# Third layer's attention scores taken for all four 32-row strips at once, with every engine's order redrawn

## The chip, the cores and the metric

The kernel runs on the 8 cores of one Trainium2 chip. Each core works on its own 4 of the 32 batches and holds all the weights; the cores do not talk to each other. The metric is device time in microseconds (us) of the slowest core, less is better. "TensorE" is PE in the profile, "VectorE" DVE, "ScalarE" ACT, "GpSimd" POOL.

## What is computed

Four blocks in a row on x of 32 x 128 x 128, all in float32. Cut to what matters here, the third block is:

```
ada = c @ W_ada + b_ada                      # shifts, scales, gates
h = layernorm(x) * (1 + scale1) + shift1
Q, K, V = h @ Wq + bq, h @ Wk + bk, h @ Wv + bv      # 16 heads of width 8
scores = einsum('bqhd,bkhd->bhqk', Q, K) / sqrt(8)
attn_out = softmax(scores) @ V                       # 128 x 128 for each of 16 heads
x = x + gate1 * (attn_out @ Wo + bo)
x = x + gate2 * (gelu(h2 @ W1 + b1) @ W2 + b2)       # h2: the second norm
```

The first block is the same kind with 16 heads of width 64, the second has one head of width 128, the fourth is a graph attention of 16 heads over the first 20 nodes with a mask, in two directions, which ends in `x + relu(...)`.

## The kernel before

**Groups and streams.** `SIZES = (1, 1, 1, 1)`: each of a core's four batches is a group of its own, g = 0 to 3. A group passes through four streams of steps: the front (first block's attention, letters A to D for the groups 0 to 3), the mid (its MLP and the second block, J to M), the back (the third block, S to V) and the end (the fourth block, b, c, d, f). Two more letters, s and e, stand for the setup and for the edge labels of the fourth block.

**What sets the order.** `ORDERS` holds for each of the engines PE, DVE, ACT and POOL a string of letters: one letter is one step of that stream, and `weave` issues the steps' instructions on that engine in that order. Nothing is scheduled while the program runs: each engine executes its own string from left to right and waits at semaphores. `BANK_OF` deals one of the 8 PSUM banks to each result in the order in which TensorE's steps begin them. The DMA queue's order is written out apart and is the same throughout.

**The third block's attention** (`back_steps`, and the `back` functions of each engine). The 16 heads of a batch are four strips of 32 rows (four heads of width 8 each), u = 0 to 3. GpSimd makes `km`, the keys spread over the heads of a strip (L713). A strip's scores are 512 columns, one whole PSUM bank ("A", u), written by two matmuls of 256 columns with 32 rows (L1071); in the trace each float32 matmul is two MATMUL instructions, a transpose one. Per strip, VectorE takes the row maximum (L1381), ScalarE takes four exponentials of 128 x 128 with their sums (L850, ACTIVATE and ACTIVATION_READ_ACCUMULATOR), TensorE turns the four results (L1079, steps T2 and T2'), ScalarE copies them out (L856). When all four strips are there, step V2 multiplies by V (L1089), then `o2`, `y2`, the norm, the MLP (L950, L955) and the result `x3T` (L1430) follow.

Before, a batch's scores are two steps: S2 with k = 0 takes the strips 0 and 1, S2 with k = 1 the strips 2 and 3. The steps follow as S2(0), E2(0), S2(1), T2(0), T2'(0), E2(1), T2(1), T2'(1), V2.

**The end** of a group goes: `sum3`, `self3` (L920; VectorE L1443, L1449), `qk3` (L920, L1119; VectorE L1333, L1457; GpSimd L736), `u3` five times (scores L1134, mask L1472 and L1476, maximum L1479, GpSimd L749, exponentials L890, sums L1484, L1486, GpSimd L753, turns L1144, copies L893, product L1151), then `y3` (L914, L897) and the store.

## Time and profile before

| | |
|---|---|
| time, median of 3 runs | 170.07 us (169.96 to 170.47) |
| time of the profiled execution | 170.23 us |
| span of its slowest core (core 5) | 168.5 us |
| spans of the 8 cores | 166.4 to 168.5 us |
| busy TensorE / VectorE / ScalarE / GpSimd | 154.6 / 128.2 / 119.2 / 65.4 us |
| instructions | 4314 |

The span runs from the first to the last instruction of the core. The profiled execution's time is 1.7 us above its slowest span, and 0.16 us above the median of the runs. All rows further down are of core 5 unless a row names another one. Busy time of TensorE holds weight loads apart (PEld); both overlap.

### The profile page before, as it was taken

Reading aid. Unit: us, or ns where it says so; the run is one execution under the profiler, and the core shown is the slowest. Engines: PE = TensorE matmul, PEld = TensorE weight load, DVE = VectorE, ACT = ScalarE, POOL = GpSimd, SP = SyncE. Lnnn points to the kernel's source line nnn. Section 1 sums busy time; section 2 is a strip of 40 time slices with the busy share of each in tenths; the row PEclk is TensorE's granted clock in tenths of the full one; section 3 lists DMA queues with packets and bytes.
Section 4 is the critical chain, followed back from the end, with each engine's and each line's share of the span. In section 5 each row is a group of like instructions: output and inputs, shape, how many; then the busy total and the mean of one; then the engine's idle time right before and its main releaser. Section 6 shows DMA issues by size and latency. Waiting matters only on the chain.

```text
span 168.5 us, 4314 instructions; the slowest of 8 cores (166.4 to 168.5 us)
## 1 busy us (share of the span) xinstructions
PE 154.6 (92%) x1416; PEld 130.0 (77%) x1416; DVE 128.2 (76%) x490; ACT 119.2 (71%) x442; POOL 65.4 (39%) x126
## 2 busy tenths in 40 slices
PE   5799999999999999999998987889899897996893
PEld 4599999879989988789886765678677786884571
DVE  0558776778989999877889687576878769899951
ACT  3606897999568689843389899759799987731642
POOL 1112523789417156423242421521411315437820
PEclk9999999999999999999999999999999999998555
DMA  2989996300000000000000000000000000000002
GB/s 60 240 240 315 227 283 212 120 0 4 0 4 2 2 2 4 0 4 0 0 0 2 4 2 0 4 0 4 0 0 0 4 2 2 4 0 0 0 4 62
DMA packets 6461, 7.63 MB, mean 45 GB/s; under 512 B 547, under 2 KB 5464, under 8 KB 6440
## 3 DMA queue, kind: packets, MB, share of 16 engines
q1 hardware_dynamic: 5952, 7.07, 14.8%
q10 hardware_dynamic: 488, 0.29, 0.8%
q8 instruction: 12, 0.20, 0.5%
q14 instruction: 9, 0.07, 0.1%
HBM read 7.09 MB, written 0.26 MB: 44 GB/s over the span
## 4 chain that ended last, share of the span: by engine, by line
PE 65%; DVE 15%; issue 6%; POOL 5%; ACT 5%; DMA 2%; SPq 0%; DVEq 0%; POOLq 0%
PE bank L936 9%; PE bank L988 6%; PE bank L950 6%; PE bank L980 5%; PE bank L1003 5%; PE bank L1014 4%; PE bank L997 4%; PE bank L914 4%; PE bank L920 3%; PE bank L1079 3%; PE bank L1071 3%; ACT space L850 2%; DMA cond_raw<-in_cond 2%; PE bank L1144 2%; PE bank L955 2%
## 5 line engine op out<-in xcount | busy, mean ns | idle before, releaser
L638 POOL TENSOR_TENSOR rstd<-veps,half 128x1 f32<-128x1 f32 x24 | 13.2, 551 | 44.2 <-DVE veps L1238 32.2
L686 POOL TENSOR_TENSOR space<-space,frinv 128x256 f32<-128x256 f32 x32 | 19.3, 613 | 17.5 <-DVE frinv L1278 17.3
L796 ACT ACTIVATE space<-bank,fnegmax 128x128 f32<-128x128 f32 x64 | 22.8, 380 | 2.5 <-DVE fnegmax L1273 2.2
L850 ACT ACTIVATE space<-bank,negmax 128x128 f32<-128x128 f32 x64 | 22.7, 397 | 0.3 <-DVE negmax L1381 0.2
L821 ACT ACTIVATE mhid<-bank,col 128x128 f32<-128x128 f32 x48 | 14.3, 368 | 7.0 <-PE bank L950 6.7
L936 PE MATMUL bank<-mhT,w_qkv 128*128 128x128 f32 x128 | 17.7, 288 | 0.2 <-DVE mhT L1251 0.2
L936 PEld LDWEIGHTS bank<-mhT,w_qkv 128*128 128x128 f32 x128 | 16.4, 203 | 0.9 <-DVE mhT L1251 0.6
L802 ACT ACTIVATE space<-bank 128x256 f32<-128x256 f32 x32 | 11.2, 393 | 6.3 <-PE bank L997 6.3
L850 ACT ACTIVATION_READ_ACCUMULATOR space<-bank,negmax 128x1 f32 x64 | 15.2, 238 | 0.0
L950 PE MATMUL bank<-mhT,w_up 128*128 128x128 f32 x96 | 14.4, 280 | 0.5 <-DVE mhT L1251 0.5
L1273 DVE TENSOR_REDUCE fnegmax<-bank 128x2 f32<-128x256 f32 x32 | 11.6, 416 | 3.6 <-PE bank L988 3.6
L796 ACT ACTIVATION_READ_ACCUMULATOR space<-bank,fnegmax 128x1 f32 x64 | 14.0, 219 | 0.0
L950 PEld LDWEIGHTS bank<-mhT,w_up 128*128 128x128 f32 x96 | 12.3, 192 | 1.3 <-DVE mhT L1251 1.1
L1381 DVE TENSOR_REDUCE negmax<-bank 128x4 f32<-128x512 f32 x16 | 10.3, 684 | 3.5 <-PE bank L1071 3.5
L914 PE MATMUL bank<-ident,mz 128*128 128x128 f32 x36 | 10.7, 302 | 2.1 <-DVE mz L1246 1.3
L1251 DVE TENSOR_SCALAR mhT<-bank,mod 128x128 f32<-128x128 f32 x24 | 9.6, 402 | 2.0 <-PE bank L914 1.6
L807 ACT ACTIVATE space<-bank 128x256 f32<-128x256 f32 x16 | 5.9, 389 | 7.0 <-PE bank L936 7.0
L988 PE MATMUL bank<-space 64*128 64x128 f32 x128 | 10.4, 291 | 0.0
L980 PE MATMUL bank<-w_qkv,mhT 128*128 128x128 f32 x64 | 10.1, 295 | 0.0
L997 PE MATMUL bank<-ident,space 128*128 128x128 f32 x64 | 10.1, 273 | 0.0
L980 PEld LDWEIGHTS bank<-w_qkv,mhT 128*128 128x128 f32 x64 | 8.5, 201 | 1.6 <-issue 0.8
L856 ACT ACTIVATE space<-bank 128x512 f32<-128x512 f32 x16 | 9.6, 632 | 0.0
(181 smaller groups left out, 404.3 us busy)
## 6 DMA issues: line engine op xcount, KB each, us to landing
w_mod<-in_w_mod SPq DMA_DIRECT2D x1, 896.0 KB, 16.8
w_qkv<-in_w_qkv SPq DMA_DIRECT2D x1, 768.0 KB, 9.1
w_up<-in_w_up SPq DMA_DIRECT2D x1, 768.0 KB, 8.1
w_down<-in_w_down SPq DMA_DIRECT2D x1, 768.0 KB, 11.0
w_out<-in_L_cond_W_out SPq DMA_DIRECT2D x1, 512.0 KB, 14.3
w_l<-in_w_l SPq DMA_DIRECT2D x2, 256.0 KB, 8.6
w_raw<-in_w SPq DMA_DIRECT2D x1, 512.0 KB, 6.9
adj<-in_mask_BxSxSx_ik SPq DMA_DIRECT2D x1, 440.0 KB
```

The costliest lines, as they stand in the source:

```text
L638: pool.tensor_tensor(w[g].rstd[:, stat, 0:n], w[g].veps[:, stat, 0:n], half[:, 0:n], ALU.pow).then_inc(rstd_ready.of(g), 1)
L686: pool.tensor_tensor(p, p, wide(w[g].frinv[:, u, :], D), ALU.mult).then_inc(fnormed.of(g), 1)
L796: ins = act.activation(w[g].fprobs[:, u % NP, b, :], P.bank(("S", u))[:, tok(b)], ACT.Exp, bias=w[g].fnegmax[:, u, b:b + 1], accum_out=w[g ...
L821: act.activation(part.hid[:, c, 0:P.t], P.result(f"f{l}_{c}"), ACT.Gelu, bias=col[:, b1 + c:b1 + c + 1]).then_inc(P.free_sem(f"f{l}_{c}"), 1)
L850: ins = act.activation(w[g].probs[:, u % NP, i, :], P.bank(("A", u))[:, tok(i)], ACT.Exp, bias=w[g].negmax[:, u, i:i + 1], accum_out=w[g]. ...
L914: ins = pe.transpose(P.bank(result)[:, tok(b)], src[:, b, :] if len(src.shape) == 3 else src[:, tok(b)], ident[:, :])
L936: ins = pe.matmul(P.bank(result)[:, tok(j * P.n, P.n)], w_qkv[:, c * P.together + j, weights, :], w[P.g].fhT[:, 0:P.t], start=True, stop=True)
L950: pe.matmul(P.result(result), w_up[:, l, tok(c)], part.hT[:, 0:P.t], start=True, stop=True).then_inc(P.full_sem(result), 1)
L980: ins = pe.matmul(P.bank(f"v_{c}")[:, tok(j * P.n + b)], w[g].fhT[:, tok(b)], w_qkv[:, c * P.together + j, 2, :], start=True, stop=True)
L988: ins = pe.matmul(P.bank(("S", 2 * c + r))[:, tok(b)], w[g].fq[rows, c % 2, tok(b)], w[g].fk[rows, c % 2, tok(b)], start=True, stop=True)
L997: ins = pe.transpose(P.bank(("T", u))[:, tok(b)], w[g].fprobs[:, u % NP, b, :], ident[:, :])
L1273: dve.tensor_reduce(w[g].fnegmax[:, u, :], P.bank(("S", u))[:, 0:TH].rearrange("p (b k) -> p b k", b=PAIR), AX.X, ALU.max, negate=True).th ...
```

## The change

`back_steps` no longer has pairs of strips: one step S2 writes the scores of all four strips into four banks, in the order u = 0, 1, 2, 3 for the first 256 columns and again for the second. Its row maxima are spread: strips 0 and 1 in VectorE's S2, strips 2 and 3 in E2(0) and E2(1). Each T2 step now turns one strip, and an exponential step E2 stands ahead of each T2 but the last. With these steps `ORDERS` and `BANK_OF` are other strings from the first letters on; how many instructions of each kind there are is unchanged. Of the tables one line is shown, the code is whole but for renamed indices on GpSimd.

```diff
-def back_steps(size):
+def back_steps():
     steps = norm_steps(4) + [Step("kq2", 0, ["k2", "q2"], ["k2", "q2"]), Step("v2", 0, ["v2"], ["v2"])]
-    for s in range(2 * size + 1):
-        for what, lag in (("S2", 0), ("T2", 1), ("T2'", 1), ("E2", 0)):
-            w = s - lag
-            if not 0 <= w < 2 * size:
-                continue
-            begins, ends = {"S2": ([("A", 2 * w), ("A", 2 * w + 1)], [("A", 2 * w)]),
-                            "E2": ([], [("A", 2 * w + 1)]),
-                            "T2": ([("T", 2 * w)], [("T", 2 * w)]),
-                            "T2'": ([("T", 2 * w + 1)], [("T", 2 * w + 1)])}[what]
-            steps.append(Step(what, w, begins, ends))
-        if s >= 2 and s % 2 == 0:
-            b = s // 2 - 1
-            steps.append(Step("V2", b, [f"a2_{b}"], [f"a2_{b}"]))
+    steps.append(Step("S2", 0, [("A", u) for u in range(S4)], [("A", 0)]))
+    for u in range(S4):
+        if u + 1 < S4:
+            steps.append(Step("E2", u, [], [("A", u + 1)]))
+        steps.append(Step("T2", u, [("T", u)], [("T", u)]))
+    steps.append(Step("V2", 0, ["a2_0"], ["a2_0"]))
...
-        "VSSTLLUTSSTVUbUUbTVTTUUUTUbTVbVTUUVbTTTUUUTVTVUTVTUVTUUTfUTfcfUUcfUbUfUUcdbdcdcdbdffcfdcdcdbfcd"
+        "MSSUSMTMUTSSMTMTSSTTVVUVTbVVUTbUTUVTbcVUcVVUbVVcUbVcVUUcVUVbVdVdbdVbVVVdVVdVVcffffbfddcdcffcdff"
...
                     elif what == "S2":
-                        exps(2 * k)
+                        exps(0)
                     elif what == "E2":
-                        exps(2 * k + 1)
+                        exps(k + 1)
                     elif what == "T2":
-                        probs_out(2 * k)
-                    elif what == "T2'":
-                        probs_out(2 * k + 1)
+                        probs_out(k)
...
                     elif what == "S2":
-                        b = k // 2
-                        if k % 2 == 0:
-                            pe.wait_ge(*km_ready.nth(g, b))
-                        banks_free(P, drained=["q2"] if k == 0 else [], empty=[("A", u) for u in (2 * k, 2 * k + 1)])
+                        pe.wait_ge(*km_ready.nth(g, 0))
+                        banks_free(P, drained=["q2"], empty=[("A", u) for u in range(S4)])
                         for n in range(2):
-                            for u in (2 * k, 2 * k + 1):
-                                ins = pe.matmul(P.bank(("A", u))[:, tok(2 * n, 2)], w[g].qk[strip(u), 0, tok(b)],
-                                                flat(w[g].km[strip(u), b % 2, 2 * n:2 * n + 2, :]), start=True, stop=True)
+                            for u in range(S4):
+                                ins = pe.matmul(P.bank(("A", u))[:, tok(2 * n, 2)], w[g].qk[strip(u), 0, tok(0)],
+                                                flat(w[g].km[strip(u), 0, 2 * n:2 * n + 2, :]), start=True, stop=True)
...
                     elif what == "S2":
-                        row_max(2 * k)
-                        row_max(2 * k + 1)
-                    elif what == "T2'" and k % 2 == 1:
-                        b = k // 2
-                        dve.wait_ge(*P.drained(("A", 2 * k + 1)))
+                        row_max(0)
+                        row_max(1)
+                    elif what == "E2" and k < 2:
+                        row_max(k + 2)
+                    elif what == "T2" and k == S4 - 1:
+                        b = 0
+                        dve.wait_ge(*P.drained(("A", k)))
```

**Where instructions move.** In these rows `_0` to `_3` is the group, and line numbers above about L700 are 14 to 18 lower in the changed file (L1071 is L1053 there, L1079 is L1061, L1089 is L1071).

TensorE at the first scores of the third block. Before, it is group 0, the strips 0 and 1 alone, then other groups' MLP and norm, and then the strips 2 and 3:

```order
L1071 MATMUL bank6<-km_0,qk_0 128x256
L1071 MATMUL bank3<-km_0,qk_0 128x256
L1071 MATMUL bank6<-km_0,qk_0 128x256
L1071 MATMUL bank3<-km_0,qk_0 128x256
L928 MATMUL bank1<-w_down,mhid_3 128x128 x4
L955 MATMUL bank4<-mhid_2,w_down 128x128 x4
L914 MATMUL bank5<-ident,mz_1 128x128
L1071 MATMUL bank7<-km_0,qk_0 128x256
L1071 MATMUL bank2<-km_0,qk_0 128x256
L1071 MATMUL bank7<-km_0,qk_0 128x256
```

Now it is group 1, and all four strips in four banks:

```order
L1053 MATMUL bank5<-km_1,qk_1 128x256
L1053 MATMUL bank7<-km_1,qk_1 128x256
L1053 MATMUL bank0<-km_1,qk_1 128x256
L1053 MATMUL bank6<-km_1,qk_1 128x256
L1053 MATMUL bank5<-km_1,qk_1 128x256
L1053 MATMUL bank7<-km_1,qk_1 128x256
L1053 MATMUL bank0<-km_1,qk_1 128x256
L1053 MATMUL bank6<-km_1,qk_1 128x256
L898 MATMUL bank4<-ident,mz_0 128x128
L912 MATMUL bank3<-w_down,mhid_2 128x128 x4
```

The two matmuls of each strip stood two apart before and stand four apart now. Ahead of these rows stand 752 TensorE instructions of the trace before, and 783 in the changed order.

ScalarE from the first exponentials of the third block on (`space_g,rsum_g` the exponentials, L850 before and L836 now; `space_g<-bank 128x512` the copies, L856 and L842). Before:

```order
L850 ACTIVATE space_0,rsum_0<-bank6,negmax_0 128x128 x4
L850 ACTIVATE space_0,rsum_0<-bank3,negmax_0 128x128 x4
L850 ACTIVATE space_0,rsum_0<-bank7,negmax_0 128x128 x4
L826 ACTIVATE mhid_1<-bank1,col 128x128
L856 ACTIVATE space_0<-bank4 128x512
L826 ACTIVATE qk_3<-bank6,col 128x128
L856 ACTIVATE space_0<-bank5 128x512
L850 ACTIVATE space_0,rsum_0<-bank2,negmax_0 128x128 x4
L856 ACTIVATE space_0<-bank4 128x512
L826 ACTIVATE mhid_2<-bank5,col 128x128
L838 ACTIVATE mhid_1,msums_1<-bank6,msums_1 128x128
L850 ACTIVATE space_3,rsum_3<-bank3,negmax_3 128x128 x4
```

Now:

```order
L836 ACTIVATE space_1,rsum_1<-bank5,negmax_1 128x128 x4
L812 ACTIVATE qk_0<-bank1,col 128x128
L836 ACTIVATE space_1,rsum_1<-bank7,negmax_1 128x128 x4
L842 ACTIVATE space_1<-bank5 128x512
L836 ACTIVATE space_1,rsum_1<-bank0,negmax_1 128x128 x4
L836 ACTIVATE space_0,rsum_0<-bank2,negmax_0 128x128 x4
L836 ACTIVATE space_0,rsum_0<-bank3,negmax_0 128x128 x4
L842 ACTIVATE space_0<-bank2 128x512
L836 ACTIVATE space_0,rsum_0<-bank4,negmax_0 128x128 x4
L842 ACTIVATE space_0<-bank5 128x512
L836 ACTIVATE space_0,rsum_0<-bank7,negmax_0 128x128 x4
L812 ACTIVATE qk_2<-bank0,col 128x128
```

Before, 8 strips' exponentials (groups 0 and 3) stand in a row, then 17 smaller ACTIVATEs, 12 of them gelus, then the 8 of groups 1 and 2. Now 12 strips (groups 1, 0, 2) stand in a row, with 10 copies and 7 small ACTIVATEs among them, and the 4 of group 3 come later.

VectorE in the end stage of the group that comes last, from `sT` on (L1449 before, L1433 now). Before, that is group 2:

```order
L1449 SCALAR_TENSOR_TENSOR sT_2<-bank3,col,q3_2 128x128
L1484 TENSOR_REDUCE rsum3_3<-space_3 128x16
L1486 RECIPROCAL rinv3_3<-rsum3_3 128x16
L1464 TENSOR_TENSOR vb3_1<-bank6,blk3 80x256
L1472 TENSOR_TENSOR bank1<-bank1,keep 128x160
L1472 TENSOR_TENSOR bank0<-bank0,keep 128x160
L1476 TENSOR_TENSOR space_1<-bank1,nbias 128x160
L1476 TENSOR_TENSOR space_1<-bank0,nbias 128x160
L1479 TENSOR_REDUCE nmax3_1<-space_1 128x16
L1333 TENSOR_SCALAR q3_2<-bank5,col 128x128
L1333 TENSOR_SCALAR q3_2<-bank2,col 128x128
L1457 TENSOR_SCALAR k3_2<-bank7,col 128x20 x2
```

Now it is group 3:

```order
L1433 SCALAR_TENSOR_TENSOR sT_3<-bank6,col,q3_3 128x128
L1468 TENSOR_REDUCE rsum3_2<-space_2 128x16
L1470 RECIPROCAL rinv3_2<-rsum3_2 128x16
L1315 TENSOR_SCALAR q3_3<-bank1,col 128x128
L1315 TENSOR_SCALAR q3_3<-bank0,col 128x128
L1441 TENSOR_SCALAR k3_3<-bank3,col 128x20 x2
L1474 SCALAR_TENSOR_TENSOR q3_0<-bank5,bout3,sT_0 128x128
L1476 SCALAR_TENSOR_TENSOR q3_0<-q3_0,x3T_0 128x128
L1448 TENSOR_TENSOR vb3_3<-bank2,blk3 80x256
L1456 TENSOR_TENSOR bank4<-bank4,keep 128x160
L1456 TENSOR_TENSOR bank7<-bank7,keep 128x160
```

Before, eight instructions of the groups 3 and 1 stand between `sT_2` and `q3_2` and `k3_2` (sums of group 3, then `vb3_1`, mask and maximum of group 1). Now two of group 2 do, and group 3's own mask follows at once but for the two of group 0's result. In all, 145 TensorE and 53 VectorE instructions stand behind the last group's x3T in the trace before; in the changed order it is 102 and 33.

## Rows read from the trace of the kernel before

**Rows 1.** The page: span, busy times, and TensorE in 40 slices with its granted clock

```profile
span 168.5 us, 4314 instructions; the slowest of 8 cores (166.4 to 168.5 us)
PE 154.6 (92%) x1416; PEld 130.0 (77%) x1416; DVE 128.2 (76%) x490; ACT 119.2 (71%) x442; POOL 65.4 (39%) x126
...
PE   5799999999999999999998987889899897996893
...
PEclk9999999999999999999999999999999999998555
```

**Rows 2.** Stretches: length; busy us (x) of PE, PEld, DVE, ACT, POOL; PEclk; DMA

```profile
8.00:80.00 72.00, 71.83 (x690) 64.41 (x690) 59.03 (x232) 51.33 (x209) 33.58 (x62) 1.00 0.29 84
88.00:104.00 16.00, 14.15 (x126) 10.73 (x124) 12.69 (x49) 15.30 (x75) 4.67 (x9) 1.00 0.01 2
88.00:112.00 24.00, 20.43 (x198) 16.06 (x196) 17.87 (x73) 21.11 (x93) 7.53 (x15) 1.00 0.01 2
112.00:147.20 35.20, 32.71 (x309) 26.91 (x307) 27.86 (x98) 30.39 (x105) 10.48 (x20) 1.00 0.01 2
147.20:168.40 21.20, 16.43 (x145) 11.57 (x144) 15.07 (x53) 7.41 (x17) 9.34 (x17) 0.68 0.04 13
```

**Rows 3.** Timeline of TensorE at group 0's first two strips: start, length

```profile
85.74 1.13 PE L1071 MATMUL bank<-km,qk 32*128 32x256 f32 x8
```

**Rows 4.** Groups of TensorE's matmuls that use strips: busy us together, mean ns of one

```profile
L1071 PE MATMUL bank<-km,qk 32*128 32x256 f32 x64 | 9.1, 400 | 0.0
L1134 PE MATMUL bank<-kbd,q 32*128 32x80 f32 x64 | 5.6, 296 | 2.0 <-POOL kbd L736 1.9
L1089 PE MATMUL bank<-space,vm 128*32 128x128 f32 x128 | 4.3, 276 | 0.0
```

**Rows 5.** The chain of work in 96 to 104 us: start, length, what

```profile
96.48 0.70 DVE negmax L1381
...
98.71 0.35 ACT mhid L838 x2
...
99.23 1.39 ACT space L850 x8
100.62 0.49 ACT space L856
```

**Rows 6.** Group 2's V2 on the chain, and the stretch up to its x3T

```profile
134.05 1.01 PE bank L1089 x32
...
134.00:147.20 13.20, 12.02 (x125) 10.65 (x124) 10.78 (x40) 10.46 (x22) 5.21 (x11) 1.00 0.01 4
```

**Rows 7.** Timeline of the last group's end stage, 146.9 to 152.7 us

```profile
146.89 0.34 DVE L1430 SCALAR_TENSOR_TENSOR x3T<-bank,mod,qk 128x128 f32<-128x128 f32 x1
...
148.28 0.39 PE L920 MATMUL bank<-x3T,w 128*128 128x128 f32 x2
...
149.14 0.26 DVE L1449 SCALAR_TENSOR_TENSOR sT<-bank,col,q 128x128 f32<-128x128 f32 x1
...
150.18 0.52 PE L1119 MATMUL bank<-sT,w 128*128 128x20 f32 x4
150.27 0.55 DVE L1472 TENSOR_TENSOR bank<-bank,keep 128x160 f32<-128x160 f32 x2
...
151.38 0.49 DVE L1479 TENSOR_REDUCE nmax<-space 128x16 f32<-128x320 f32 x1
151.78 0.60 DVE L1333 TENSOR_SCALAR q<-bank,col 128x128 f32<-128x128 f32 x2
152.30 0.38 DVE L1457 TENSOR_SCALAR k<-bank,col 128x20 f32<-128x20 f32 x2
```

**Rows 8.** The last copy out, and two cores' spans with their mean granted clock

```profile
165.98 0.28 ACT L897 ACTIVATE x<-bank 128x128 f32<-128x128 f32 x1 [0.15 <-PE bank L914]
...
core 2: 166.4 us, clock 0.985
...
core 5: 168.5 us, clock 0.960
```

56 lines of the change are left out of this document (26 added, 30 removed).

## The prediction, written before the changed kernel was run

> **What bounds the kernel now.** I read the page first. TensorE is busy for 154.6 of 168.5 us, the other engines for 128.2 or less, and its row of tenths shows where it is not full: the start, a dip after the middle, and the end [rows 1]. The view by stretches sizes this [rows 2]. From 8 to 80 us TensorE is busy for 71.83 of 72 us: the fronts and most of the mids are bound by TensorE, and no order of the same work can be quicker there. From 88 to 112 us it is busy for 20.43 of 24.0 us while ScalarE is busy for 21.11, in the first 16 of them for 15.30. This is where the first two groups' exponentials of the third block run: ScalarE is the bound, and TensorE, which issues in order, stands at a turn whose exponentials aren't there. From 112 to 147.2 us both have gaps (32.71 and 30.39 of 35.2). Behind 147.2 us, where the last group's x3T is written, TensorE has 145 instructions left and a granted clock of 0.68 on the mean, that is, mostly its lower level of 1.2 GHz: the slices after 154 us read 5 [rows 1, 2]. The timeline shows why this part takes 19 us [rows 7]: one group's chain of small steps, with VectorE behind on other groups' masks. Group 2's k3 matmuls end at 150.18 + 0.52 = 150.70 us, and VectorE gets to them at 152.30 us, after mask, addition and maximum of another group. The last copy out ends at 166.26 us [rows 8].
>
> So there are three regimes: TensorE, then ScalarE, then a chain.
>
> **The change, part by part.** The sum is made against the span, 168.5 us. Its execution took 170.23 us, 0.16 above the median of 170.07 us; I apply the difference to the median.
>
> *Up to the first scores of the third block.* 783 TensorE instructions stand ahead of them now, 752 before, both with all the fronts, in a stretch bound by TensorE. The letters differ (three groups together and the fourth late, where two and two were), the price of an instruction does not: 31 x 71.83 / 690 = 3.2 us come earlier and are missing later, 0 in sum. The first scores then start at 85.7 + 3.2 = 89 us [rows 2, 3]. If a group now waits in its mid, the other groups' front covers it, as the 71.83 of 72 us show for the order before [rows 2]; without that cover it would cost what 88 to 112 us shows, 3.6 us. I keep +3 for the range.
>
> *The scores themselves.* Two strips take 8 instructions in 1.13 us [rows 3], and over the kernel 9.1 us for 64, 0.142 us each [rows 4]. No row shows four strips of 32 rows at once. The nearest is L1089, where four column strips of 128 columns run: 4.3 us for 128, 0.034 us each; for 256 columns twice that, 0.068 us, so 16 instructions in 1.1 us. The lower bound of the gain is none (strips overlap by twos only: L1134, small strips by twos, 5.6 / 64 = 0.088 us for 80 columns [rows 4]). I take 1.1 us per batch instead of 2.27, as strips in different rows and banks have nothing in common but the queue: a gain of 1.1 us per batch in TensorE's time, 4.5 us if all four counted. The Trainium skill (TensorE: Matmul & The Clock Gate, "Why this matters for your kernels") has four tiles of 32 rows at 3.07 times the rate of one. By it and the pair's time the step would be 1.13 x 4 / 3.07 = 1.5 us, an estimate, and the gain 0.8 us per batch.
>
> *Three batches' attention in a row.* Here three of these four gains go. ScalarE now has 12 strips before the next table load, with 10 copies and 7 small ACTIVATEs: 12 x 1.39 + 10 x 0.49 + 7 x 0.3 = 23.7 us [rows 5]. At the rate of 88 to 104 us, 15.30 of 16, that is 24.8 us, and 1.3 us ahead of it for the first bank's two halves and its maximum (0.70 us) [rows 2, 5]: 26.1 us. TensorE's work in the same part of its order is 219 instructions: 48 of L1071 at 0.142 (6.8 us), 64 of L1089 at 0.034 (2.2 us) and 107 others. Those cost (20.43 - 24 x 0.142 - 64 x 0.034) / 110 = 0.135 us each between 88 and 112 us, so 14.4 us. Together 23.4 us at the old price, about 20 at the new. TensorE is not the bound. Before, this regime cost 24.0 - 20.43 = 3.6 us over its work, so 23.4 and 3.6, 27.0 us. Difference: -0.9 us. Bounds: ScalarE as full as in the whole of 88 to 112 us (21.11 of 24) gives 26.9 and 1.3, 28.2 us, +1.2; ScalarE without any gap gives 23.7 us, -3.3. Queued behind a waiting turn are the projections and MLP parts of the other groups, which every group's chain needs later.
>
> *The fourth batch's scores* stand alone, with MLPs and end stages around them: the gain of 1.1 us counts, 0 at worst.
>
> *Work moved ahead of the last x3T.* Behind it 145 instructions stood, now 102: 43 are done earlier. They are end-stage ones. L1134 costs 0.088 us, L1089's kind 0.034 us at full clock [rows 4]; the mean behind 147.2 us, at the lower clock, is 16.43 / 145 = 0.113 us [rows 2]. So 1.5 to 4.9 us; I take 0.072 us each, 3.1 us. TensorE has gaps of 2.5 us from 112 to 147.2 us, which can take some of it: +2.3 us.
>
> *From the last group's V2 to its x3T.* Before, 13.2 us with TensorE busy for 12.02, V2's own 1.01 in it [rows 6]. It is a chain too: projection, norm, MLP. Now 83 instructions fill it where 93 did (125 less V2's 32), and 8 to 9 us of work, so TensorE idles more if the chain keeps its length. Between 0 and +2.6 us, I take +0.8.
>
> *The end.* The last group's chain has less in its way: VectorE has 33 instructions behind x3T, not 53, and between sT and k3 two of another group, not eight. What rows 7 show as late goes: k3's 1.6 us, and 0.4 us ahead of sT (its matmul ends at 148.67, sT starts at 149.14). At VectorE's mean of 15.07 / 53 = 0.28 us [rows 2] the 20 fewer would be 5.7 us at most; I take -2.7 us, between 2.0 and 5.7 and near the lower, since much of VectorE's work runs while the chain is on GpSimd or ScalarE. The low clock stays: TensorE still idles between these steps.
>
> Sum: -0.9 - 1.1 + 2.3 + 0.8 - 2.7 = -1.6 us. Span 166.9 us, time 170.07 - 1.6 = **168.5 us**.
>
> **Rivals.**
>
> *A: ScalarE and the banks, slower.* Four banks are filled at once and emptied one strip at a time, 1.39 us each [rows 5], so the last of them is held for over 5 us. With two groups in that state all 8 banks are gone, and TensorE stands. For it: 12 strips stand in a row and ScalarE already limits 88 to 112 us. Against: the third batch's scores stand behind most turns of the first two. It decides if the stretch from the first scores of the third block to the end of the twelfth strip's exponentials takes over 27.0 + 0.7 + 0.5 = 28.2 us, as the other terms make -0.7 us and 0.5 us can be told from nothing. With 30.6 us (TensorE's 3.6 us of gaps of before doubled, on 27.0) the sum is -0.7 + 3.6 = +2.9: 173.0 us; at the threshold it is 170.6. Between them, nearer to the threshold: 171.4 us. The Trainium skill (TensorEngine Tiling, "PSUM Bottleneck") says the same in general: tiling quickens TensorE, not the emptying of PSUM, and the copy can then be the bound. The trace bears it out as far as ScalarE's 15.30 of 16 us go. Chance 0.20.
>
> *B: The clock.* Before, the granted clock fell only at the end, though TensorE idled for 3.6 us in 24 [rows 1, 2]. If deeper gaps make it fall in the third block for some 10 us, the instructions there cost up to twice their time: +5 us, 173 us. Between cores the clock at the end alone makes 2.1 us (166.4 and 168.5 [rows 8]). Chance 0.05.
>
> *C: Moved, not removed.* Strips don't overlap by fours, or their gain falls into waits, and the end gains what the moved work costs (+2.3 + 0.8 - 2.7 = +0.4 us, and the middle -0.5): 170.0 us. Chance 0.13.
>
> *D: The gaps take the moved work* and the end is near its bound: 2.5 us of gaps in 112 to 147.2 us take 3.1 us but for 0.6, and the end gains 3.2 instead of 2.7: -0.9 - 1.1 + 0.6 + 0 - 3.2 = -4.6: 165.5 us. Chance 0.17.
>
> **How the numbers follow.** The forecast has 0.45, A 0.20, D 0.17, C 0.13, B 0.05. A difference of 0.3%, 0.5 us, is about what a measurement can tell here from none. Faster: D and most of the forecast, 0.58. The same: C and the forecast's edge, 0.16. Slower: A, B and a rest, 0.26. The forecast's own range is 167.0 to 169.9 us. The range of 8 in 10 leaves out the outer halves of D and of A, and B: 165.5 to 171.9 us.
>
> **What would show it.** In the changed profile: the four-strip scores as 16 instructions in about 1.1 us, not 2.1 (the overlap); TensorE full up to the first of them, at about 90 us; then ScalarE at 95% of about 25 us with TensorE idle for 4 us or more in it; the last x3T between 147 and 149 us, no earlier than before; and from there to the last copy 16 to 17 us, not 19. I am wrong if TensorE has gaps before 88 us (the redrawn order starves it), if the last x3T comes after 150 us, or if the end is as long as before because another group's chain, or GpSimd, holds it.

## The result: 0.8% slower, 171.48 us against 170.04 us

The changed kernel took 171.48 us (median of 8 runs, 170.43 to 172.01), the kernel before 170.04 us (169.55 to 170.47): a ratio of 1.0084, interval 1.0064 to 1.0105. 168.5 us had been forecast. Run three times more, on three chips, it gave 1.0097 [1.0065, 1.0128], 1.0043 [1.0017, 1.0070] and 1.0108 [1.0070, 1.0146]. Some executions are longer on a whole die at a lower granted clock; the ratios leave them out, the medians further down do not.

The page of the profiled execution (172.01 us), which answers to [rows 1]:

```profile
span 170.3 us, 4319 instructions; the slowest of 8 cores (166.8 to 170.3 us)
PE 153.3 (90%) x1416; PEld 129.5 (76%) x1416; DVE 128.9 (76%) x490; ACT 119.2 (70%) x442; POOL 65.4 (38%) x126
...
PE   6899999999999999999998878879998998976582
...
PEclk9999999999999999999999985899999999999955
```

TensorE's row of tenths reads 7 in two slices of its dip after the middle (one before), and the granted clock has a dip of its own before the end. The list of cores, which answers to [rows 8], shows that not all have it:

```profile
core 0: 169.7 us, clock 0.979
...
core 2: 167.6 us, clock 0.968
core 3: 167.7 us, clock 0.959
core 4: 170.3 us, clock 0.956
...
core 7: 166.8 us, clock 0.987
```

Core 7 ends at 166.8 us, where the slowest core was forecast (166.9), and core 4 is 3.5 us behind it. The cores of the kernel before lie 2.1 us apart. The stretches of core 7, on which the clock fell nowhere before the end (up to the scores; to the end of the twelfth strip's exponentials; to the last x3T; to the last copy), answer to [rows 2]:

```profile
8.00:80.00 72.00, 71.52 (x673) 64.06 (x673) 59.92 (x237) 51.92 (x212) 34.25 (x64) 1.00 0.30 84
...
90.20:116.00 25.80, 20.36 (x218) 15.91 (x217) 18.70 (x63) 25.61 (x118) 6.37 (x11) 1.00 0.01 2
116.00:150.20 34.20, 32.18 (x315) 25.77 (x314) 29.38 (x108) 27.42 (x80) 12.89 (x26) 1.00 0.01 2
150.20:164.80 14.60, 10.27 (x102) 7.32 (x102) 10.25 (x33) 5.07 (x13) 6.41 (x11) 0.88 0.05 15
```

ScalarE is busy for 25.61 of the 25.8 us behind the first scores, TensorE for 20.36. The four-strip step itself, on the timeline of TensorE, answers to [rows 3]:

```profile
90.19 1.15 PE L1053 MATMUL bank<-km,qk 32*128 32x256 f32 x16
```

Sixteen instructions take 1.15 us where eight took 1.13: all four strips run at once, and over the kernel (core 4; busy us together, mean ns of one) they take half of what they took, which answers to [rows 4]:

```profile
L1053 PE MATMUL bank<-km,qk 32*128 32x256 f32 x64 | 4.7, 405 | 0.6 <-ACT space L842 0.4 <-ACT space L836 0.2
```

So the change does what it says, and TensorE's saving becomes waiting (5.4 us of gaps in the 25.8 us above). The last group's end stage on core 4, which answers to [rows 7]:

```profile
151.69 0.34 DVE L1414 SCALAR_TENSOR_TENSOR x3T<-bank,mod,qk 128x128 f32<-128x128 f32 x1
...
153.39 0.35 DVE L1433 SCALAR_TENSOR_TENSOR sT<-bank,col,q 128x128 f32<-128x128 f32 x1
...
154.34 0.52 PE L1101 MATMUL bank<-sT,w 128*128 128x20 f32 x4
...
154.90 0.38 DVE L1441 TENSOR_SCALAR k<-bank,col 128x20 f32<-128x20 f32 x2
```

VectorE now takes k3 0.04 us after its matmuls end (154.86 us), not 1.6 us: from x3T to there 3.2 us, before 5.4.

**Three things make a core late.** The first is on core 4. Two stretches of core 4, and then the first of them on core 5 of the kernel before:

```profile
92.00:100.80 8.80, 6.42 (x56) 5.15 (x56) 7.83 (x26) 8.62 (x45) 2.03 (x3) 1.00 0.00 0
100.80:107.60 6.80, 5.95 (x30) 5.30 (x30) 2.59 (x8) 5.30 (x22) 1.56 (x3) 0.50 0.00 0
```

```profile
92.00:100.80 8.80, 8.16 (x59) 6.38 (x60) 6.61 (x24) 8.11 (x39) 3.16 (x6) 1.00 0.01 4
```

In 8.8 us TensorE stands for 2.4 us, in pieces of which the longest is 0.89, and then its clock is at 1.2 GHz for 6.8 us; before, it stood for 0.6 us there. From the first scores to the twelfth strip takes 27.6 us on this core, 25.8 on core 7. The clock fell like this on cores 2, 4, 5 and 6 (on core 2 for 3.4 us), not on the others, whose stretch has the same gaps (core 7: also 6.42 of 8.8), and on no core before. How much TensorE stands in 8.8 us does not tell the cores apart. Core 5 before, and then core 7 of the changed kernel, on neither of which it fell:

```profile
103.00:111.80 8.80, 6.68 (x73) 5.49 (x74) 5.86 (x29) 6.71 (x22) 2.86 (x6) 1.00 0.01 2
```

```profile
97.30:106.10 8.80, 5.50 (x45) 4.58 (x48) 5.69 (x21) 8.75 (x41) 2.00 (x3) 1.00 0.00 0
```

They stand for 2.1 and 3.3 us there.

The second is on core 0, which starts the third block's scores at 91.9 us, core 2 at 89.1. ScalarE and TensorE of core 0, ScalarE and TensorE of core 2, then ScalarE of core 5 before:

```profile
29.26 0.39 ACT L775 ACTIVATE adjf<-adj 128x220 f32<-128x220 int32 x1 [1.51 <-DMA adj<-in_mask_BxSxSx_ik]
```

```profile
30.06 1.07 PE L1148 MATMUL bank<-w_mod,condT 128*32 128x512 f32 x8 [1.25 <-ACT space L793]
```

```profile
26.42 0.41 ACT L775 ACTIVATE adjf<-adj 128x220 f32<-128x220 int32 x1
```

```profile
27.56 1.06 PE L1148 MATMUL bank<-w_mod,condT 128*32 128x512 f32 x8
```

```profile
29.69 0.39 ACT L789 ACTIVATE adjf<-adj 128x220 f32<-128x220 int32 x1
```

The redrawn ScalarE order converts the masks from 26.4 us on, 3.3 us earlier than before. On core 0 their load lands at 29.2 us. ScalarE waits 1.51 us, the copy behind it is late, and TensorE stands 1.25 us at the modulation step, which wants the bank. TensorE being full from there on (71.5 of the 72 us from 8 to 80 us on core 7), none of it comes back. Of the eight cores of this profile core 0 alone waits so; in the four profiles of the changed kernel TensorE does on 4 of 32 cores.

The third comes earlier and needs no wait. The same eight projections of the first block, on core 2 and on core 4:

```profile
10.18 1.13 PE L920 MATMUL bank<-mhT,w_qkv 128*128 128x128 f32 x8
```

```profile
10.66 1.78 PE L920 MATMUL bank<-mhT,w_qkv 128*128 128x128 f32 x8
```

The eight ahead of them take 2.1 us on both cores, about twice the 1.13 us. The trace's first record of a full granted clock is at 10.0 us on core 2, 12.1 on core 4 and 12.9 on core 1 (the views print 1.00 ahead of it too). The seven cores that do not wait for the masks reach the scores at 89.1 to 90.4 us, in the order of that record but for cores 4 and 7, which lie 0.1 us apart. So core 4's 90.2 us come from here and not from the masks.

### The profile page after: what moved, and what is told of

Its sections match the earlier page's. It is cut to its first block, busy times and chain, and to the rows that moved or that the text cites. A ratio compares the mean times of both kernels' runs of the same rounds, so it can differ in the third digit from the quotient of the medians.

```text
span 170.3 us, 4319 instructions; the slowest of 8 cores (166.8 to 170.3 us)
## 1 busy us (share of the span) xinstructions
PE 153.3 (90%) x1416; PEld 129.5 (76%) x1416; DVE 128.9 (76%) x490; ACT 119.2 (70%) x442; POOL 65.4 (38%) x126
## 4 chain that ended last, share of the span: by engine, by line
PE 61%; DVE 16%; ACT 14%; issue 3%; DMA 2%; POOL 1%; ACTq 0%; DVEq 0%
PE bank L920 9%; ACT space L836 7%; PE bank L934 6%; PE bank L972 5%; PE bank L987 5%; PE bank L964 5%; PE bank L998 4%; PE bank L981 4%; PE bank L898 4%; PE bank L912 3%; PE bank L939 2%; PE bank L904 2%; DMA bias_rows<-in_bias_rows 2%; DVE negmax L1363 2%; PE bank L1061 2%
## 5 line engine op out<-in xcount | busy, mean ns | idle before, releaser
L679 POOL TENSOR_TENSOR space<-space,frinv 128x256 f32<-128x256 f32 x32 | 19.1, 613 | 16.8 <-DVE frinv L1260 16.4
L836 ACT ACTIVATE space<-bank,negmax 128x128 f32<-128x128 f32 x64 | 22.9, 402 | 1.1 <-DVE negmax L1363 1.1
L788 ACT ACTIVATE space<-bank 128x256 f32<-128x256 f32 x32 | 11.8, 404 | 7.2 <-PE bank L981 7.2
L836 ACT ACTIVATION_READ_ACCUMULATOR space<-bank,negmax 128x1 f32 x64 | 15.6, 243 | 0.0
L782 ACT ACTIVATION_READ_ACCUMULATOR space<-bank,fnegmax 128x1 f32 x64 | 14.9, 232 | 0.0
L793 ACT ACTIVATE space<-bank 128x256 f32<-128x256 f32 x16 | 6.4, 406 | 9.8 <-PE bank L920 9.8
L1061 PE MATMUL bank<-ident,space 128*128 128x128 f32 x64 | 11.4, 311 | 1.2 <-ACT space L836 1.1
L981 PE MATMUL bank<-ident,space 128*128 128x128 f32 x64 | 10.8, 278 | 0.1
L842 ACT ACTIVATE space<-bank 128x512 f32<-128x512 f32 x16 | 9.9, 638 | 1.2 <-PE bank L1061 1.2
L1061 PEld LDWEIGHTS bank<-ident,space 128*128 128x128 f32 x64 | 8.2, 157 | 2.6 <-ACT space L836 1.2
```

The lines of the kernel that those rows point to most:

```text
L679: pool.tensor_tensor(p, p, wide(w[g].frinv[:, u, :], D), ALU.mult).then_inc(fnormed.of(g), 1)
L782: ins = act.activation(w[g].fprobs[:, u % NP, b, :], P.bank(("S", u))[:, tok(b)], ACT.Exp, bias=w[g].fnegmax[:, u, b:b + 1], accum_out=w[g ...
L836: ins = act.activation(w[g].probs[:, u % NP, i, :], P.bank(("A", u))[:, tok(i)], ACT.Exp, bias=w[g].negmax[:, u, i:i + 1], accum_out=w[g]. ...
L981: ins = pe.transpose(P.bank(("T", u))[:, tok(b)], w[g].fprobs[:, u % NP, b, :], ident[:, :])
L1061: ins = pe.transpose(P.bank(("T", u))[:, tok(i)], w[g].probs[:, u % NP, i, :], ident[:, :])
```

## The experiments

One table for all: time and ratio to the kernel before on the same chip; then from the profile, over the eight cores, the start of the third block's first scores, from there to the end of the twelfth strip's exponentials, from there to the last x3T, on how many cores the granted clock fell between 88 and 125 us, and the span of the slowest core.

```
kernel                       median us  ratio [95%]              scores      to 12th    to x3T     falls  span
before                       170.04     -                        85.1-85.7   38.7-39.0  22.7-22.8    0    168.5
after                        171.48     1.0084 [1.0064, 1.0105]  89.1-91.9   25.7-27.9  34.1-34.2    4    170.3
x9  after again              171.71     1.0097 [1.0065, 1.0128]  89.2-90.6   25.8-27.8  34.1-34.2    3    170.0
x15 after, third             171.10     1.0043 [1.0017, 1.0070]  89.3-91.7   25.7-28.0  34.1-34.2    3    169.6
x18 after, fourth            171.87     1.0108 [1.0070, 1.0146]  89.3-91.3   25.8-27.9  34.1-34.3    2    170.2
x1  pairs                    172.04     1.0075 [1.0043, 1.0107]  89.5-93.0   25.8-27.9  34.1-34.3    1    171.6
x2  merge alone              173.94     1.0210 [1.0168, 1.0253]  85.2-86.6   40.1-41.8  23.6-24.5    4    172.2
x3  waits filled (48)        172.96     1.0138 [1.0105, 1.0171]  89.2-90.8   26.8-26.9  34.7-34.8    0    171.0
x4  no sums                  170.09     0.9973 [0.9950, 0.9995]  89.9-91.2   23.6-23.7  35.1-35.2    0    168.5
x5  w_mod first              172.48     1.0118 [1.0076, 1.0160]  90.5-92.9   25.8-27.3  34.1-34.2    1    171.0
x6  w_mod first, filled (16) 172.50     1.0107 [1.0070, 1.0144]  90.1-92.6   26.1-26.3  34.1-34.2    0    170.3
x7  w_mod first, last strip  173.84     1.0204 [1.0150, 1.0258]  90.7-93.0   25.8-26.4  35.2-35.2    2    171.8
x10 w_mod first again        171.04     1.0066 [1.0033, 1.0099]  89.1-91.2   25.8-27.9  34.1-34.2    1    168.8
x11 modulation step later    172.82     1.0153 [1.0127, 1.0178]  91.4-92.4   25.7-27.9  34.1-34.2    2    170.9
x12 the same, filled (16)    172.93     1.0152 [1.0126, 1.0178]  91.0-94.4   26.1-26.3  34.1-34.2    0    171.3
x13 masks converted later    171.94     1.0092 [1.0057, 1.0127]  90.7-91.6   25.8-25.9  34.2-34.2    0    169.5
x14 the same, filled (16)    172.13     1.0108 [1.0073, 1.0142]  90.8-92.1   26.2-26.3  34.1-34.2    0    170.4
x16 masks loaded first       171.77     1.0087 [1.0050, 1.0123]  89.1-90.5   25.8-27.9  34.1-34.2    4    169.2
x17 the same, filled (8)     170.42     1.0018 [0.9990, 1.0045]  89.1-90.3   25.9-26.1  34.1-34.2    0    168.3
```

x8 (w_mod first, sums on VectorE; 173.26 us, 1.0172 [1.0130, 1.0215]) is told below. x1 to x4 ran on one chip, x5 to x8 on a second, x9 to x12 on a third, x13 to x15 on a fourth, x16 to x18 on a fifth.

**x1: the strips in pairs within the step.**

```
-                        for n in range(2):
-                            for u in range(S4):
+                        for n, u in [(n, u) for p in (0, 2) for n in range(2) for u in (p, p + 1)]:
```

> The changed kernel with its sixteen score matmuls of a batch issued as two pairs of strips (strips 0 and 1, then 2 and 3), so that only two overlap at a time; orders, banks and steps stay. It adds some 1.1 us of TensorE work to each of the four batches, three of them in the stretch in which ScalarE is full. Theory A (the saved TensorE time turned into waiting for ScalarE): the added time lies in TensorE's waits, the run is 171.0 to 172.0 us, and the stretch from the first scores to the end of the twelfth strip's exponentials stays at 26 to 27 us; TensorE waits less there, so the clock may fall on fewer cores. Theory B (TensorE is still what ends last in that stretch): 1.1 us more for each batch, 174.5 to 176 us.

The timeline of TensorE on core 7:

```profile
90.18 1.16 PE L1053 MATMUL bank<-km,qk 32*128 32x256 f32 x16
```

The step takes 1.16 us as before: issued in pairs, the four strips still ran together, as nothing stands between the pairs. So it undid nothing and is one more run of the changed kernel; it neither bears out nor refutes a theory. Its core 4 starts the scores at 93.0 us: ScalarE waited 2.1 us for the masks there, TensorE 1.8 us at the modulation step, and then the clock was low:

```profile
31.20:34.60 3.40, 3.40 (x19) 3.40 (x18) 2.76 (x11) 2.64 (x14) 2.07 (x4) 0.50 0.46 172
```

**x2: the merge without the new orders.**

```
-            begins, ends = {"S2": ([("A", 2 * w), ("A", 2 * w + 1)], [("A", 2 * w)]),
+            begins, ends = {"S2": ([("A", u) for u in range(S4)] if w == 0 else [], [("A", 2 * w)]),
...
-                            for u in (2 * k, 2 * k + 1):
+                            for u in range(S4):
```

> The kernel before, with its own orders on every engine, in which the first of the two score steps issues all four strips (four-way overlap, four banks) and the second issues nothing; bank numbers are dealt again where the longer lives ask for it. Theory A (the merge itself is harmless and the redrawn orders brought the loss): 168.8 to 170.2 us, at or under the kernel before. Theory B (the merge brings the loss itself, by holding four banks and by TensorE's longer waits, in which the clock falls): 171 us or more. If the clock falls in the third block also here, the merge and not the order makes it fall.

2.1% slower: theory B. Core 1, from the first scores to the twelfth strip, and TensorE's waits of 0.9 us or more at the merged step in it:

```profile
85.70:125.80 40.10, 30.78 (x302) 24.72 (x302) 27.35 (x103) 32.91 (x136) 10.97 (x20) 1.00 0.01 2
```

```profile
PE bank L1073 <- ACT mhid L826: 1.4, 1, 1.4
...
PE bank L1073 <- ACT mhid L821: 0.9, 1, 0.9
PE bank L1073 <- ACT space L856: 0.9, 1, 0.9
```

The same stretch on core 7 of the kernel before:

```profile
85.50:124.20 38.70, 34.46 (x303) 27.15 (x302) 28.83 (x109) 33.79 (x141) 11.25 (x20) 1.00 0.01 2
```

The merge takes 3.7 us off TensorE's busy time and adds 5.1 us of gaps, 3.2 of them in front of the merged step, which wants four empty banks. So in the old orders the merge alone costs more than the whole change does (2.1% against 0.8%), and the redrawn orders did not bring the loss as a whole.

**x3: TensorE's waits filled.**

```
-                        banks_free(P, drained=[("A", u)], empty=[("T", u)])
+                        banks_free(P, empty=[("T", u)])
+                        if g < NG - 1:
+                            fill(P.bank(("T", u)), 4)
+                        banks_free(P, drained=[("A", u)])
```

> The changed kernel with four needless transposes of the identity put into the bank of each transpose step of the third block of groups 0 to 2, ahead of the wait for that strip's exponentials: 48 more instructions that occupy TensorE while it waits. Theory A (the granted clock falls because TensorE waits for ScalarE, and costs the slowest core 1.5 to 2 us): no core shows a lower clock between 99 and 108 us, the stretch from the first scores to the twelfth strip's exponentials is 25.7 to 26.3 us on every core, and the run is 169.8 to 170.7 us. Theory B (the clock there is beside the point, since ScalarE is what ends last): the run stays at 171.2 to 172 us, or is some tenths slower for the 48 instructions.

No core fell, as theory A says, but 48 fillers cost 1.0 us on every core in the stretch and 0.6 behind it: slower than unfilled, and 2.3 us above theory A's range. The dose was too high to read the price of the fall.

**x4: the sums left out.**

```
-                                             bias=..., accum_out=w[g].rsum[:, u, i:i + 1])
+                                             bias=...)
```

> The changed kernel with the exponentials of the third block issued without the running sum (the sums are set to 1 once for a batch, so the division by them is left out of what is computed); this removes 64 reads of the accumulator, 0.25 us each, 4 us of ScalarE in each batch. Theory A (ScalarE bounds the stretch after the first scores): the stretch to the twelfth strip's exponentials shrinks from 26 to 27.5 us to 21.5 to 23.5 us, where TensorE with its 22.2 us of work takes over, the clock does not fall there, and the run is 166.5 to 169 us. Theory B (the stretch is bound by the chain through TensorE's turns): under 1 us of gain, 170.5 to 171.5 us.

The stretch shrinks to 23.7 us and no clock falls. By the ratios the run is 1.7 us under x1 (0.9973 and 1.0075, same chip), which is the changed kernel but for the order of those sixteen matmuls, and not at theory A's 166.5 to 169 us. The sum of records, 12 us for 48 reads, misled: the reads lie beside the next ACTIVATE. On core 0:

```profile
90.50:114.20 23.70, 19.19 (x210) 14.93 (x209) 18.07 (x61) 21.96 (x74) 6.37 (x11) 1.00 0.01 2
```

ScalarE's busy time fell from 25.61 to 21.96 us, 0.08 us for each read and not 0.25, and ScalarE is still the fullest engine. Of the 2.1 us won, 1.0 is given back up to the last x3T (35.1 for 34.1), where TensorE is the fuller one.

**x5 to x8: the modulation weights loaded first, alone and with one thing more.** I took the gap of TensorE at its modulation step for a wait for their load.

```
             load(w_qkv[:, 4:C0, :, :], ...)
+            load(w_mod[:, 2:NMOD, :], ...)
             load(w_out[:, :, :], ...)
-            load(w_mod[:, 2:NMOD, :], ...)
```

> The changed kernel with two loads of SyncE's queue exchanged: the 0.9 MB of modulation weights now ahead of the 0.5 MB of the first layer's output weights; nothing else is touched. In the changed kernel TensorE's step that multiplies with those weights has moved from 35.5 us to 27.6 us, and on some cores it waits there for the load (1.25 us on core 0). Theory A (that wait makes some cores late, and one core of eight nearly always has it): TensorE waits at the step on no core, the first scores of the third block begin within 89.0 to 90.5 us on every core instead of 89.1 to 91.9, and the run is 170.3 to 171.2 us. Theory B (the other cores' late start comes from elsewhere, or the output weights are now waited for instead): first scores as spread as before and 171.4 to 172 us.

> As the kernel with the modulation weights loaded first, and two needless transposes in each transpose step of the third block's first two batches (16 instructions instead of the 48 of the earlier run, which cost 1.0 us in the stretch). Theory A (the drop of the clock between 99 and 108 us costs 1.5 to 2 us where it comes, and little filling prevents it): no core drops there, the stretch from the first scores to the twelfth strip's exponentials is 25.8 to 26.3 us on every core, and the run is 169.3 to 170.3 us. Theory B: the run is the same as with the load moved alone, within 0.3 us, since a core without the drop has some other loss, or the filler costs what it saves.

> As the kernel with the modulation weights loaded first, and ScalarE's copy of the last batch's fourth strip ahead of the third batch's first-half activations of the feed-forward layer, with VectorE's reciprocal for that batch ahead of the second layer's masked scores. Theory A (the last batch's chain waits for this copy, 0.6 us of its own behind four activations and their table load): its last result before the end stage comes 1.0 to 2.0 us earlier (33 instead of 34.1 us after the twelfth strip's exponentials) and the run gains 0.5 to 1.5 us on the kernel with the load moved. Theory B (the activations put back are as late for the third batch's end stage as the copy was for the last): no gain, or up to 0.5 us slower.

> As the kernel with the modulation weights loaded first, and the sums over the fourth strip's exponentials of the first three batches taken by VectorE in one reduction (about 0.7 us each) instead of by four reads of ScalarE's accumulator (0.25 us each). Nothing is left out. Theory A (ScalarE is full in the stretch after the first scores and VectorE, 18.7 us busy of 25.8, has room): the stretch shortens by 0.5 to 1 us to about 25 us, the clock falls on fewer cores, and the run gains 0.3 to 1.5 us. Theory B (VectorE's reduction stands ahead of the row maxima of the next batch, so what ScalarE saves it waits for): the stretch stays at 25.8 us or grows.

x6 adds x3's filling, with 2 transposes and g < 2; x7 moves a ScalarE and a VectorE step of the last batch; x8 gives `tensor_reduce` on VectorE the sums of strip 3. On this chip all eight cores of all four had a lower granted clock, 0.81, from 17.6 to 21.3 us on, for 5 to 15 us (core 0 of x5, 19 to 35 us):

```profile
19.00:35.00 16.00, 16.00 (x136) 14.28 (x135) 11.11 (x42) 13.17 (x60) 8.26 (x15) 0.82 0.65 183
```

So x5's first scores are late on every core, and I hold only the stretches behind them against others. In x6 no core fell, for 0.4 us of filling, and its time is x5's. x7 is worse by 1.0 us from the twelfth strip to the last x3T, on every core: in TensorE's order the third batch's MLP stands ahead of the last batch's V2 and now waits for its activations, so theory B holds (core 5):

```profile
139.22 0.68 PE L939 MATMUL bank<-mhid,w_down 128*128 128x128 f32 x4 [0.82 <-ACT mhid L807]
```

x8's stretch took 25.6 to 25.7 us, 27.6 on the one core whose clock fell: theory B, with accumulator reads as cheap as x4 showed them.

**x9 to x12: the same on a third chip, and the modulation step later.** x11 moves TensorE's modulation step, and ScalarE's copy of its result with it, to about 35 us; x12 adds x6's filling. On TensorE:

```
-L1148 MATMUL bank<-w_mod,condT 32x512 x4
 L964 MATMUL bank<-w_qkv,mhT 128x128 x4
...
 L972 MATMUL bank<-space 128x128 x8
+L1148 MATMUL bank<-w_mod,condT 32x512 x4
```

> The changed kernel as it is, on the chip of the three kernels that follow. In the four runs with the modulation weights loaded first, every core showed a granted clock of 0.81 from about 18 to 20 us on, for 5 to 15 us; the changed kernel's first profile, from another chip, shows 1.0 there. Theory A (that dip comes with the chip, not with the order of the loads): this kernel shows it too if it runs on such a chip. Theory B (it comes with the order of the loads): this kernel shows 1.0 from 18 to 35 us whatever the chip, and the next one 0.81. Time: 171.0 to 172.0 us.

> The kernel with the modulation weights loaded first once more, beside the changed kernel on one chip. If the 0.81 dip belonged to the other chip: no dip here, first scores within 89.0 to 90.5 us on every core, 0.3 to 1.0 us faster than the changed kernel of the same chip. If the dip comes with the order of the loads: dip again, first scores at 90.5 to 93 us and 0.5 to 1.2 us slower than the changed kernel.

> The changed kernel with one move of its redrawn order taken back in part: TensorE's step that multiplies with the modulation weights stands some seventeen steps later, at about 33 us instead of 27.6 (35.5 before), and ScalarE's copy of its result with it; loads and all else stay. Theory A (some of eight cores wait for the weights at 27.6 us and are the slowest): no core waits at the step, TensorE's lag between the cores does not grow after 13 us, the first scores begin within 1.4 us of each other (2.8 in the changed kernel's profile, 3.5 in the run with pairs), and the run is 0.3 to 1.0 us faster than the changed kernel beside it. Theory B (the wait is filled later, or something waits for the step's result): no difference.

> The kernel with the modulation step later, and two needless transposes in each transpose step of the third block's first two batches. In the run that had these 16 instructions the stretch from the first scores to the twelfth strip's exponentials was 26.2 us on all eight cores without a drop of the clock, against 25.8 without and 27.3 to 27.9 with the drop. Theory A (the two losses of the slowest core are the wait for the weights and this drop): both gone, last result before the end stage at 149.5 to 150.5 us on every core, and the run at 169.5 to 170.5 us, no slower than the kernel before. Theory B (the slowest core's time comes mostly from the clock of the last 15 us): 171 us or more with both gone.

Neither x9 nor x10 has the dip to 0.81, so it came with the chip. x10 is 0.5 us under x9 by the ratios, with overlapping intervals, but my reason fell: with its weights in earlier the step still waits on two cores, and in x11, where it is gone from there, the next step does. Core 3 of x10, TensorE's timeline, and core 3 of x11, its waits from 27 to 29.5 us:

```profile
28.88 1.06 PE L1148 MATMUL bank<-w_mod,condT 128*32 128x512 f32 x8 [1.26 <-ACT space L793]
```

```profile
PE bank L964 <- ACT space L788: 1.1, 1, 1.1
```

In both, ScalarE had waited just before (1.5 and 1.2 us) for the masks. x11 and x12 are slower since the step, where I put it, makes every core wait 1.27 us for ScalarE's copies. x12 has no fall between 88 and 125 us and is no faster than x11; on its core 2 TensorE waits 1.6 us at 28 us, the clock is low from 30.6 to 34.0 us, and the scores start at 94.4 us.

**x13 to x15: the masks converted later.** On ScalarE, the first of the two conversions:

```
-L775 ACTIVATE adjf<-adj 128x220
 L793 ACTIVATE space<-bank 128x256
...
+L775 ACTIVATE adjf<-adj 128x220
 L782 ACTIVATE space,frsum<-bank,fnegmax 128x128 x2
```

> The changed kernel with ScalarE's first two conversions of the masks moved behind the copy of the modulation rows, to about 30 and 31 us instead of 26.4 and 27.9; nothing else moves. Theory A (ScalarE's wait for the masks' load, which lands between 26 and 29.3 us, holds back the copies that TensorE waits for at 28 us): no core waits there, the lag between the cores does not grow after 13 us, the first scores begin at 89.0 to 90.5 us, and the run is 0.2 to 1.0 us faster than the changed kernel beside it. Theory B (GpSimd and VectorE, which take the masks on, then wait and pass it on): first scores later than 89 us on the best core, no gain.

> As the kernel with the masks converted later, and two needless transposes in each transpose step of the third block's first two batches. With this filling none of 16 cores in two runs lost the clock between 99 and 109 us, and the stretch from the first scores to the twelfth strip's exponentials was 26.2 us on all; without it 1 to 4 of 8 cores lost it and took 27.3 to 27.9. Theory A (the wait for the masks and the drop are what the slowest core pays): the run comes to 169.7 to 170.7 us, as the kernel before. Theory B (0.4 us of filling on every core outweighs it, or the slowest core is slow by its clock at the end): 171 us or more.

> The changed kernel as it is, beside the two others. From its two profiles: cores at 89.1 to 91.9 us at the first scores, the drop at 100 to 107 us on about 3 of 8 cores, 171.5 to 171.7 us.

In x13 no core waits at 28 us, and the first scores lie within 0.9 us of each other, as theory A says; but all come 1 us later, for another reason, on every core (core 0, TensorE):

```profile
32.01 0.44 PE L981 MATMUL bank<-ident,space 128*128 128x128 f32 x2 [0.31 <-POOL space L679]
33.15 0.55 PE L981 MATMUL bank<-ident,space 128*128 128x128 f32 x3 [0.70 <-POOL space L679]
```

The masks' next stage is on GpSimd, ahead of the normalisation that TensorE waits for: theory B too. No gain is left. No clock fell in x13 although nothing was filled, and x14, filled, is no faster (172.13 and 171.94).

**x16 to x18: the masks loaded earlier, no order touched.** x17 adds x3's filling with 1 transpose and g < 2, eight in all.

```
-            load(w_out[:, :, :], ...)
             load(w_mod[:, 2:NMOD, :], ...)
...
                 load(adj1[b * NK3:(b + 1) * NK3, :], ...)
+            load(w_out[:, :, :], ...)
```

> The changed kernel with the 0.5 MB load of the first layer's output weights moved in SyncE's queue from ahead of the modulation weights to behind the masks; no engine's order changes. Those weights are first used at 47.5 us and all loads are in by about 30. Theory A (the wait for the masks is what makes the lag grow at 28 us): ScalarE waits for the masks on no core, TensorE has no gap at 28 us nor at 32 us, the first scores begin at 89.0 to 90.5 us, and the run is 0.2 to 0.9 us faster than the changed kernel beside it, 170.4 to 171.2 us, still slower than the kernel before. Theory B (other cores take its place as the slowest, by the clock's drop at 100 to 107 us and at the end): within 0.2 us of the changed kernel.

> As the kernel with the masks loaded earlier, and one needless transpose in each transpose step of the third block's first two batches (8 instructions). Two for each step held the clock on 24 of 24 cores and cost 0.4 us. Theory A: one for each holds it too and costs 0.2 us; no core drops between 99 and 109 us, the stretch to the twelfth strip's exponentials is 26.0 us on every core, last result before the end stage at 149.2 to 150.7 us, and the run is 169.8 to 170.6 us, as fast as the kernel before and no faster. Theory B (one is too few): the drop on 1 to 4 of 8 cores, 170.5 to 171.2 us.

> The changed kernel as it is, beside the two others: 171.1 to 171.7 us; ScalarE's wait for the masks on 0 to 2 cores, the clock's drop at 100 to 107 us on 1 to 4.

x16 has no gap at 28 or 32 us and its first scores lie at 89.1 to 90.5 us, yet its time is x18's (171.77 and 171.87): the clock fell on four cores, and they are the slowest, theory B. x17 holds the clock on all eight. By the ratios it is 1.2 us faster than x16 and 1.5 faster than x18, with intervals that do not overlap, and not to be told from the kernel before. No run has the eight fillers with the loads left where they were, so what the moved load adds to them isn't known; alone it added nothing. Core 4 of x17, the stretch that ran ahead of the fall, and the one to the twelfth strip:

```profile
92.00:100.80 8.80, 6.84 (x61) 5.61 (x60) 7.71 (x27) 8.63 (x46) 2.14 (x3) 1.00 0.00 0
89.80:115.80 26.00, 21.15 (x226) 16.79 (x225) 18.77 (x63) 25.65 (x118) 6.40 (x11) 1.00 0.01 2
```

Between 88 and 125 us the clock fell on 24 of 96 cores in the twelve unfilled profiles with the new orders and all sums, and on none of 40 in the five filled ones. Against the unfilled run beside it filling gained time once (x17), and not in x6, x12 and x14, which have 16 fillers and beside which the clock fell on 1, 2 and 0 cores. Only x4 was faster than the kernel before (0.27%), and it leaves the sums out.

## Why the prediction was wrong

Faster by 1.6 us was forecast, slower by 1.4 us was measured. Three steps failed. The clock was taken to hold until the end, and its fall cost the slowest core 1.9 us. "0 in sum" up to the first scores left out that cores get there late: the slowest core at 90.3 us and another at 91.9 instead of 89.0. And the terms from the twelfth strip to the last x3T (fourth batch, moved work, V2) were too small by about 0.9 us on every core.

*Up to the first scores, "0 in sum".* The price was right: 31 instructions for 3.2 us gave 89 us, and the best core has 89.1. But I asked only whether a wait in the mids would be covered, and read one core. Cores part by up to 1.3 us at 10 to 13 us already (before: 0.6 at 14 us), at the first projections, with the time at which their clock is first full; why that time differs was not tested. On some, the redrawn ScalarE order then meets a load earlier, and its wait passes through an in-order queue to TensorE: 1.25 us on core 0 in the first profile, up to 1.8 in the others. Taking that wait away alone did not change the time (x16 and x18).

*The scores.* Right: 1.1 us forecast, 1.15 measured. The estimate from the factor of 3.07 for four tiles, which the Trainium skill (TensorE: Matmul & The Clock Gate, "Why this matters for your kernels") gives, was 1.5 us; the trace decides for 1.15.

*Three batches in a row.* 26.1 us forecast, 25.8 measured, ScalarE full, TensorE idle for 5.4 us in it: right on every core whose clock held. With the fall it is 26.3 to 28.0 us.

*Fourth batch, moved work, V2.* The forecast's terms put the last x3T at 147.2 + 1.1 = 148.3 us, 33.2 us after 89.0 + 26.1 us; all cores of all four profiles of the changed kernel take 34.1 to 34.3. The fourth batch's gain, the 43 moved instructions and V2's chain were mis-sized by 0.9 to 1.1 us together; which of them is open. x7 excludes the copy of the last strip as the cheap way out.

*The end.* On cores whose clock is low from about 154 us to the end 16.3 us were forecast (19.0 before, less 2.7) and 16.4 measured: right. On the others it is 14.6 to 16.2 us, before 17.5 to 18.4.

*Rivals.* A did not come: the stretch never passed its threshold of 28.2 us (28.0 at most), and core 4's TensorE stood for 0.6 us in all ahead of the score matmuls. That its 171.4 us are next to the measured 171.48 is luck. Its wait for four banks shows only in x2. B, at 0.05, is what came, smaller: not 5 us, but 0.5 to 2.2 on the cores it meets. My ground against it was that the clock had held through 3.6 us of gaps in 24. The new order has more (5.4 us in 25.8) and sooner after the scores (2.4 us in the 8.8 us shown, before 0.6); but a later 8.8 us of the kernel before held the clock with 2.1 us of gaps, so this does not explain the fall. That needless work in the gaps holds the clock rests on the 40 filled cores without a fall and, for the time, on x17 against x16. It fell on 12 of 32 cores of the changed kernel only, and a fall on some cores and not on others with the same gaps I can't explain.

*The sum.* The forecast started from core 5 before, whose clock is low from 155 us to the end. Core 3 is of that kind after the change and had no fall: 167.7 us, 0.8 us over the forecast's 166.9, mostly the 0.9 us above. Core 7's 166.8 us meet the forecast by luck: it is 1.2 us late at the scores, and its end takes 14.6 us, with its clock low for part of it only (0.88 in the mean). The time is the slowest core's. Core 4 adds to core 3 0.9 us at the scores and 1.9 us of fall, and takes off 0.2 at the end: 90.3 + 27.6 + 34.2 + 16.2 us, and 2.0 behind the last copy, make its 170.3. With the wait and the fall gone, x17's slowest core ends at 168.3 us; of the 1.9 us between its 170.42 us and the forecast, 0.9 are the moved work and 0.8 the scores at 89.8 us instead of 89.0.

## What to carry to other kernels

Where a program's time is its slowest core's, a redrawn order has to be read on all cores: one that meets a load earlier turns the load's scatter into lateness, and a full engine behind it never makes it up. Where another engine is the bound, time saved on TensorE becomes gaps, and gaps can cost its clock. A few needless transposes in front of the waits held it here: eight for 0.1 to 0.2 us (8 cores of one profile), sixteen for 0.4 us and no gain in time, and 48 cost more than they saved. And a step merged to use TensorE better also merges its conditions (here four banks at once): alone it cost 2.1%.

## What the runs showed of the hardware that was not expected

- Four strips of 32 rows with 256 columns each take no longer than two: 16 instructions 1.15 us, 8 instructions 1.13 us, also when issued in pairs (1.16).
- A read of ScalarE's accumulator has a record of 0.25 us and costs 0.08 us, beside the next ACTIVATE.
- TensorE's clock fell to 1.2 GHz for 3.4 or 6.8 us in the middle of the kernel with no single gap over 0.9 us between the scores and the fall, on 12 of 32 cores; between 88 and 125 us it fell on none of 40 with 8 to 48 filling transposes (x3, x6, x12, x14, x17), and on none of 8 of the unfilled x13 either.
- In the changed kernel's first profile the clock is first recorded as full between 10.0 and 12.9 us, depending on the core, and the cores lie 1.3 us apart at 13 us.
- On one chip of five, all cores of four kernels ran at 0.81 of the full clock for 5 to 15 us while TensorE was full (16.00 of 16 us in the row above). The Trainium skill (TensorE: Matmul & The Clock Gate, "Seeing it yourself") describes a current limiter that takes a whole die to 13/16, 0.8125, once three of its cores run dense matmuls, for as long as the load lasts. The level agrees, and here both dies had it; but it ended after 5 to 15 us with TensorE still full (44.6 of the 45 us from 35 to 80 us on core 0 of x5), and did not show in the runs of the other four chips.
